# A transformer block in 32 attention steps: heads and scores change places at the start of a step

## The chip, the cores and the metric

The kernel runs on the 8 cores of one Trainium2 chip. Each core works alone on its eighth of the batch, with its own copy of the weights; the cores exchange nothing. The metric is the device time in microseconds (us) of the slowest core. Below, TensorE (PE in the profile) does matrix products and transposes, VectorE (DVE) and ScalarE (ACT) work element by element and are the two that read the products' results here, GpSimd (POOL) splits weights and normalises, and SyncE (SP) issues the loads and stores. PEld is the loading of TensorE's stationary operand.

## The reference

For 128 sequences of 64 tokens of 128 features, with a context of 64 tokens of 96 features each:

```python
h = _ln(x, g1, be1);  x = _attn(h, h, Wq1, Wk1, Wv1, Wo1, bo1) + x
h = _ln(x, g2, be2);  x = _attn(h, context, Wq2, Wk2, Wv2, Wo2, bo2) + x
h = _ln(x, g3, be3);  a, gate = halves of (h @ Wp + bp)
x = a * gelu(gate) @ W2 + b2 + x

def _attn(x, ctx, Wq, Wk, Wv, Wo, bo):          # 16 heads of 64
    q, k, v = x @ Wq, ctx @ Wk, ctx @ Wv
    attn = softmax(q k^T / 8)                   # for each sequence and head
    return (attn v) @ Wo + bo
```

## The kernel before, in words

A core has 16 sequences, 1024 tokens, as 8 pairs of sequences (128 tokens). The two attentions are done in 4 groups of 4 pairs each (two groups for the self attention, two for the cross attention), and each group in 8 steps: a step `s` is one pair of sequences and 8 of the 16 heads (a "half"). So there are 32 steps, 0 to 31, and then the feed-forward part. All order is written out by hand: every engine has its own loop over the steps, and semaphores join them. An engine runs its instructions in the order of its loop.

The work on one step `s` is a chain over three engines:

- `scores(s)` on TensorE: 16 products of 64 by 64 (32 records in the trace) into `scores_ps`, line 663.
- `less_max(s)` on VectorE: the row maximum (line 508), then scores less maximum into `probs` (line 511), which frees `scores_ps` (`sub_done`).
- `exp(s)` on ScalarE (line 399), then `normalise(s)` on VectorE: row sum (line 517), reciprocal, product (line 521).
- One step later, `turn(s)` on TensorE: four transposes into `turn_ps` (line 677), and `probsT_copy(s)` on ScalarE, which copies them to `probsT` (line 394).
- Two steps later, `heads(s)` on TensorE: 16 products of `probsT` with the values into `heads_ps` (line 690). Then `heads_high(s)` on ScalarE rounds them to `heads_hi` (line 405), and `heads_low(s)` on VectorE takes the rest, `heads_lo` (line 528), which frees `heads_ps`.

Beside that chain TensorE makes, in each step, projections for later steps, each of three products (high by high, high by low, low by high; lines 600 to 602) into one of two buffers `proj_ps`, from which ScalarE copies them (line 389): two key or query projections of 512 columns in steps 0 to 23, four of 256 columns in steps 24 and 25, two of 256 in steps 26 to 29, none in 30 and 31, and always the values `v(s)`. A projection waits until the buffer that it takes has been copied. Some steps have output projections (also lines 600 to 602, into `sum_ps`): one chunk in steps 5 to 8, 13 to 16 and 21 to 24, four in 9, 17 and 25, and four of half the columns in 28, 30 and 31. Steps 10, 18, 26 and 31 end with the transposes of a finished sum (`sum_turn`, line 718), steps 1, 12, 20 and 28 with those of a layer norm (`ln_turn`, line 616). Both write `turn_ps` and so wait for `probsT_copy(s - 1)`. In the step after an `ln_turn`, ScalarE first does the two layer norm copies of `ln_out` (lines 373 and 376).

TensorE's loop is in the listing below. ScalarE's, which the change leaves alone, is this:

```python
if s - 1 in LN_TURN_AT:
    ln_out(LN_TURN_AT[s - 1])
if s >= 2:
    heads_high(s - 2)
units = next_units(s)
for unit in units[:len(units) // 2]:
    proj_copy(unit)
exp(s)
for unit in units[len(units) // 2:]:
    proj_copy(unit)
if s >= 1:
    probsT_copy(s - 1)
proj_copy(("v", s, 0, None))
```

The waits that matter: `scores(s)` waits for `sub_done` of step `s - 1` and for the queries; `heads(s)` for `probsT_copy(s)`, for the copy of the values and for `heads_low(s - 1)`; `turn(s)` for the product of `normalise(s)`; `heads_low(s)` for `heads_high(s)`.

Of the kernel before, what the change touches and what calls it, by code (L numbers as in the profile page):

```python
# [56 lines left out]
def next_units(s):  # L57

    half = s // 4 + 1
    if half < HALVES - 1:  # L60
        first = 4 * (half % 2) + 2 * (s % 2)
        return [("k" if s % 4 < 2 else "q", half // 2, c, None) for c in (first, first + 1)]
    if s in (LAST_STEP, LAST_STEP + 1):
        return [("kq"[s - LAST_STEP], LAST, HCH + c, 0) for c in range(HCH)]
    if s < LAST_STEP + 6:
        n = s - LAST_STEP - 2
        return [("kq"[n // 2], LAST, HCH + 2 * (n % 2) + c, 1) for c in (0, 1)]
    return []
# [34 lines left out]
def f32(ap):  # L103
    return ap.bitcast(F32)


def wait(eng, sem, value):

    if value > 0:
        eng.wait_ge(sem, value)  # L110


def step_of(s):

    G = s // GSTEPS
    return (G // GROUPS, G % GROUPS) + (BY_DUO if G == LAST else BY_HALF)[s % GSTEPS]


def half_of(s):
    return 2 * (s // GSTEPS) + step_of(s)[3]  # L120


def block_kernel(nc, x, ctxT, wq, wk, wv, wo, bo, wp, bp, w2, b2, ln_g, ln_b, out):
    with ExitStack() as stack:
# [85 lines left out]
        def norm_cols(k):  # L210
            _, g, first, n = NORMS[k]
            return slice(g * GTOK + first * P, g * GTOK + (first + n) * P)
# [253 lines left out]
        def _(dve):  # L466
# [5 lines left out]
            def ln_stats(k):  # L472
                _, g, first, n = NORMS[k]
                before = Z_AFTER[k] - n
                wait(dve, z_done, before)
                for i in range(first, first + n):
                    if k == 0 and i % 2 == 0:
                        dve.wait_ge(x_loaded[i // 2], 16)
                    if k == 1 and i == 0:
                        dve.wait_ge(x_loaded[2], 16)  # L480
                    if k >= 2 and i == first:
                        dve.wait_ge(res_done, k - 1)
                    dve.bn_stats(stats[:, i, :], xs[:, g * GPAIRS + i, :]).then_inc(raw_stat, 1)
                for i in range(first, first + n):
                    dve.wait_ge(raw_stat, before + i - first + 1)
                    aggr = dve.bn_aggr(mean_var[:, i, :], stats[:, i, :])  # L486
                aggr.then_inc(stat_done, 1)
# [15 lines left out]
            def less_max(s):  # L503
                sc = scores_ps[:, :, 0:4 * SEQ].rearrange("p r (g k) -> p r g k", k=SEQ)
                e = probs[:, s % 2, :, :].rearrange("p (r j) (b k) -> p r (j b) k", r=2, k=SEQ)
                top = row_max[:, s % 2, :].rearrange("p (r g) -> p r g", r=2)
                dve.wait_ge(scores_full, s + 1)
                dve.tensor_reduce(top, sc, AX_X, ALU.max).then_inc(max_done, 1)  # L508
                dve.wait_ge(max_done, s + 1)
                wait(dve, turn_full, s - 1)  # L510
                dve.tensor_tensor(e, sc, top.unsqueeze(3).to_broadcast([P, 2, 4, SEQ]), ALU.subtract)\  # L511
                    .then_inc(sub_done, 1)

            def normalise(s):
                e = probs[:, s % 2, :, :].rearrange("p h (b k) -> p (h b) k", k=SEQ)
                dve.wait_ge(exp_done, s + 1)
                dve.tensor_reduce(row_sum[:, s % 2, :], e, AX_X, ALU.add).then_inc(norm_sum_done, 1)  # L517
                dve.wait_ge(norm_sum_done, s + 1)
                dve.reciprocal(row_inv[:, s % 2, :], row_sum[:, s % 2, :]).then_inc(inv_done, 1)
                dve.wait_ge(inv_done, s + 1)  # L520
                dve.tensor_tensor(e, e, row_inv[:, s % 2, :].unsqueeze(2).to_broadcast([P, 8, SEQ]), ALU.mult)\  # L521
                    .then_inc(probs_done, 1)

            def heads_low(s):
                half, i = half_of(s), step_of(s)[2]
                dve.wait_ge(heads_hi_done, s + 1)
                cols = slice(i * P, (i + 1) * P)
                dve.tensor_tensor(heads_lo[:, half % 2, :, cols].rearrange("p c (b q) -> p b c q", q=SEQ),  # L528
                                  heads_ps[:, :, 0:4 * SEQ].rearrange("p b (c q) -> p b c q", q=SEQ),
                                  f32(heads_hi[:, half % 2, :, cols]).rearrange("p c (b q) -> p b c q", q=SEQ),  # L530
                                  ALU.subtract).then_inc(heads_lo_done, 1)

            def add_residual(m):
                G, first, n = SUMS[m]
                pairs = slice(G % 2 * GPAIRS + first, G % 2 * GPAIRS + first + n)
                dve.wait_ge(sum_turned, m + 1)
                dve.wait_ge(z_done, Z_AFTER[G])
                dve.tensor_tensor(xs[:, pairs, :], turn_ps[:, first:first + n, :], xs[:, pairs, :], ALU.add)\  # L538
                    .then_inc(res_done, 1)
# [21 lines left out]
            for s in range(STEPS):  # L561
                if s - 1 in SUM_TURN_AT:
                    add_residual(SUM_TURN_AT[s - 1])
                less_max(s)
                if s >= 2:
                    heads_low(s - 2)
                if s - 1 in SUM_TURN_AT:
                    ln_stats(SUM_TURN_AT[s - 1] + 2)
                normalise(s)
# [24 lines left out]
        def _(pe):  # L594
# [56 lines left out]
            def scores(s):  # L651

                a, g, i, half = step_of(s)
                by_duo = s >= LAST_STEP and half == 1
                pe.wait_ge(proj_done, NTH["q", s // GSTEPS, HCH * half + HCH - 1, i // 2 if by_duo else None] + 1)
                wait(pe, sub_done, s)
                for j in (0, 1):
                    for b in (0, 1):
                        cols = slice(i * P + b * SEQ, i * P + (b + 1) * SEQ)
                        for c in (0, 1):  # L660
                            for r in (0, 1):
                                rows, chunk = slice(r * DH, (r + 1) * DH), half * HCH + 2 * j + c
                                mm = pe.matmul(scores_ps[c * SEQ:(c + 1) * SEQ, r,  # L663
                                                         (2 * j + b) * SEQ:(2 * j + b + 1) * SEQ],
                                               queries[rows, chunk, cols], keys[rows, chunk, cols], start=True,
                                               stop=True)
                mm.then_inc(scores_full, 1)
# [12 lines left out]
            def heads(s):  # L680

                pe.wait_ge(probsT_done, s + 1)
                pe.wait_ge(proj_done, NTH["v", s, 0, None] + 1)
                wait(pe, heads_lo_done, s)
                for j in (0, 1):
                    for c in (0, 1):
                        for r in (0, 1):
                            for b in (0, 1):
                                rows, head = slice(b * SEQ, (b + 1) * SEQ), 2 * (2 * j + c) + r
                                mm = pe.matmul(heads_ps[r * DH:(r + 1) * DH, b,  # L690
                                                        (2 * j + c) * SEQ:(2 * j + c + 1) * SEQ],
                                               vals[rows, s % 2, head * DH:(head + 1) * DH],
                                               probsT[rows, 2 * r + j, c * SEQ:(c + 1) * SEQ], start=True,
                                               stop=True)
                mm.then_inc(heads_full, 1)
# [57 lines left out]
            for unit in FIRST_UNITS:  # L753
                proj(unit)
            for s in range(STEPS):
                scores(s)
                if s >= 2:
                    heads(s - 2)
                for unit in next_units(s):
                    proj(unit)  # L760
                if s >= 1:
                    turn(s - 1)
                proj(("v", s, 0, None))
                for chunk in OUT_AT.get(s, ()):
                    output(*chunk)
                if s in SUM_TURN_AT:
                    sum_turn(SUM_TURN_AT[s])
                if s in LN_TURN_AT:
                    ln_turn(LN_TURN_AT[s])
# [66 lines left out]
```

## Time and profile before

| what | value |
|---|---|
| time, median of 3 runs | 198.61 us (198.19 to 198.78) |
| the profiled execution | 198.28 us |
| its span on the slowest core, first to last instruction | 196.5 us |
| spans of the eight cores | 194.0 to 196.5 us |
| TensorE products busy | 181.0 us, 92% of the span |
| weight loads busy | 148.8 us, 76% |
| VectorE busy | 136.8 us, 70% |
| ScalarE busy | 127.7 us, 65% |
| GpSimd busy | 65.6 us, 33% |

The profile is of core 0, the slowest. The profiled execution took 1.8 us more than its span, which lies around the first and last instructions. TensorE's products are pipelined, so that their records overlap; the distance between the starts of two pieces of work says more than the sum of their durations.

### The profile page before, as it was taken

The page shows a single profiled execution, that of the slowest core. Times are in us where ns is not written, and L with a number is a line of the kernel's source. Part 1 is how long each engine was busy: PE and PEld are TensorE (multiplying, and loading weights), DVE is VectorE, ACT ScalarE, POOL GpSimd, SP SyncE. Part 2 cuts the span into 40 slices and gives each one's busy share as a digit, 9 for nine tenths or more (in the row PEclk, how much of TensorE's full clock was granted, in tenths as well). Part 3 has the DMA queues.
Part 4 walks back from the last instruction along what each step waited for, and adds up shares of the span by engine and source line. Part 5 has one row for each costly group of instructions (what it writes and reads, how often), then busy time and mean ns, then how long its engine had stood idle before and what let it go on. Part 6 is the DMA issues. An engine that isn't in the chain of part 4 may idle for free.

```text
span 196.5 us, 6757 instructions; the slowest of 8 cores (194.0 to 196.5 us)
## 1 busy us (share of the span) xinstructions
PE 181.0 (92%) x2852; PEld 148.8 (76%) x2852; DVE 136.8 (70%) x279; ACT 127.7 (65%) x242; POOL 65.6 (33%) x113
## 2 busy tenths in 40 slices
PE   6968989999999998999999989999989999698991
PEld 6944768787787786877777868788878877598991
DVE  1380768988784798788838988877399898348450
ACT  3286588876765768767756787777466875574330
POOL 1209519155555026555400356400004900315000
PEclk9999999999999999999999999999999999999999
DMA  4996170300000000000000000000000000000101
GB/s 99 275 248 180 40 220 0 112 5 3 0 5 0 3 3 0 3 3 3 2 3 0 5 3 0 3 3 0 3 3 2 3 3 3 0 0 5 53 13 43
DMA packets 3822, 6.67 MB, mean 34 GB/s; under 512 B 944, under 2 KB 2352, under 8 KB 3792
## 3 DMA queue, kind: packets, MB, share of 16 engines
q1 hardware_dynamic: 3504, 6.23, 11.4%
q8 instruction: 23, 0.38, 0.8%
q14 instruction: 7, 0.06, 0.1%
q10 hardware_dynamic: 288, 0.00, 0.1%
HBM read 5.71 MB, written 0.52 MB: 32 GB/s over the span
## 4 chain that ended last, share of the span: by engine, by line
PE 64%; DVE 15%; ACT 7%; issue 5%; DMA 5%; SPq 1%; POOL 0%; ACTq 0%; DVEq 0%
PE proj_ps L600 11%; PE proj_ps L601 8%; PE proj_ps L602 8%; PE scores_ps L663 7%; PE heads_ps L690 5%; DMA wv_raw<-in_wv 5%; PE turn_ps L677 5%; PE sum_ps L600 4%; PE sum_ps L602 4%; PE sum_ps L601 4%; DVE row_max L508 3%; PE heads_ps L745 3%; DVE probs L511 3%; DVE row_sum L517 2%; ACT keys L389 2%
## 5 line engine op out<-in xcount | busy, mean ns | idle before, releaser
L508 DVE TENSOR_REDUCE row_max<-scores_ps 128x8 f32<-128x512 f32 x32 | 22.1, 689 | 21.2 <-PE scores_ps L663 21.2
L405 ACT ACTIVATE heads_hi<-heads_ps 128x512 fp32r<-128x512 f32 x32 | 19.1, 596 | 24.9 <-PE heads_ps L690 24.9
L517 DVE TENSOR_REDUCE row_sum<-probs 128x8 f32<-128x512 f32 x32 | 21.9, 683 | 10.3 <-ACT probs L399 9.4
L663 PEld LDWEIGHTS scores_ps<-keys,queries 64*64 64x64 f32 x1024 | 17.8, 134 | 10.8 <-issue 5.5
L528 DVE TENSOR_TENSOR heads_lo<-heads_ps,heads_hi 128x512 fp32r<-128x512 f32 x32 | 21.8, 681 | 4.3 <-ACT heads_hi L405 4.3
L275 POOL TENSOR_TENSOR var_eps<-mean_var,eps_sb 128x4 f32<-128x4 f32 (+1 forms) x7 | 1.4, 201 | 67.8 <-DVE mean_var L486 67.8
L389 ACT ACTIVATE keys<-proj_ps 128x512 f32<-128x512 f32 (+1 forms) x36 | 19.4, 545 | 5.6 <-PE proj_ps L602 5.3
L521 DVE TENSOR_TENSOR probs<-probs,row_inv 128x512 f32<-128x512 f32 x32 | 22.2, 695 | 1.1
L511 DVE TENSOR_TENSOR probs<-scores_ps,row_max 128x512 f32<-128x512 f32 x32 | 22.1, 692 | 1.1
L663 PE MATMUL scores_ps<-keys,queries 64*64 64x64 f32 x1024 | 22.2, 224 | 0.7 <-ACT queries L389 0.7
L399 ACT ACTIVATE probs<-probs 128x512 f32<-128x512 f32 x32 | 20.0, 625 | 3.7 <-DVE probs L511 3.6
L389 ACT ACTIVATE queries<-proj_ps 128x512 f32<-128x512 f32 (+1 forms) x36 | 19.6, 548 | 3.9 <-PE proj_ps L602 3.7
L677 PE MATMUL turn_ps<-ident,probs 128*128 128x128 f32 x128 | 19.4, 273 | 2.2 <-DVE xs L538 1.9
L690 PE MATMUL heads_ps<-probsT,vals 64*64 64x64 f32 x1024 | 20.8, 219 | 0.0
L677 PEld LDWEIGHTS turn_ps<-ident,probs 128*128 128x128 f32 x128 | 15.4, 140 | 5.9 <-issue 2.0
L389 ACT ACTIVATE vals<-proj_ps 128x512 f32<-128x512 f32 x32 | 19.4, 605 | 0.2
L394 ACT ACTIVATE probsT<-turn_ps 128x512 f32<-128x512 f32 x32 | 19.1, 596 | 0.5 <-PE turn_ps L677 0.4
L690 PEld LDWEIGHTS heads_ps<-probsT,vals 64*64 64x64 f32 x1024 | 18.0, 135 | 0.3 <-issue 0.2
L600 PE MATMUL proj_ps<-h_hi,wq_hi 128*128 128x512 f32 (+1 forms) x36 | 15.2, 421 | 0.1
L600 PE MATMUL sum_ps<-heads_hi,wo_hi 128*128 128x512 f32 (+1 forms) x40 | 14.2, 354 | 0.4 <-DVE heads_lo L528 0.4
L286 POOL TENSOR_SCALAR z<-xs,mean_var,rstd 128x128 f32<-128x128 f32 x18 | 14.2, 798 | 0.5
L602 PE MATMUL sum_ps<-heads_hi,wo_lo 128*128 128x512 f32 (+1 forms) x40 | 14.0, 351 | 0.0
(112 smaller groups left out, 400.4 us busy)
## 6 DMA issues: line engine op xcount, KB each, us to landing
wq_raw<-in_wq SPq DMA_DIRECT2D x2, 512.0 KB, 7.1
wo_raw<-in_wo SPq DMA_DIRECT2D x2, 512.0 KB, 8.2
wk_raw<-in_wk SPq DMA_DIRECT2D x1, 512.0 KB, 6.7
wv_raw<-in_wv SPq DMA_DIRECT2D x1, 512.0 KB, 9.4
wp_raw<-in_wp SPq DMA_DIRECT2D x1, 512.0 KB, 6.0
out_y<-xs SPq DMA_DIRECT2D x8, 64.0 KB, 1.5
c_raw<-in_ctxT SPq DMA_DIRECT2D x1, 384.0 KB, 10.7
wk_raw<-in_wk SPq DMA_DIRECT2D x1, 384.0 KB, 8.0
```

The costliest lines, as they stand in the source:

```text
L389: act.activation(dst, src, ACT.Copy).then_inc(proj_done, 1)
L508: dve.tensor_reduce(top, sc, AX_X, ALU.max).then_inc(max_done, 1)
L511: dve.tensor_tensor(e, sc, top.unsqueeze(3).to_broadcast([P, 2, 4, SEQ]), ALU.subtract)\
L517: dve.tensor_reduce(row_sum[:, s % 2, :], e, AX_X, ALU.add).then_inc(norm_sum_done, 1)
L521: dve.tensor_tensor(e, e, row_inv[:, s % 2, :].unsqueeze(2).to_broadcast([P, 8, SEQ]), ALU.mult)\
L528: dve.tensor_tensor(heads_lo[:, half % 2, :, cols].rearrange("p c (b q) -> p b c q", q=SEQ), heads_ps[:, :, 0:4 * SEQ].rearrange("p b (c q ...
L600: pe.matmul(dst, l_hi, r_hi, start=start, stop=False)
L601: pe.matmul(dst, l_hi, r_lo, start=False, stop=False)
L602: return pe.matmul(dst, l_lo, r_hi, start=False, stop=stop)
L663: mm = pe.matmul(scores_ps[c * SEQ:(c + 1) * SEQ, r, (2 * j + b) * SEQ:(2 * j + b + 1) * SEQ], queries[rows, chunk, cols], keys[rows, chun ...
L677: mm = pe.transpose(turn_ps[:, m, :], probs[:, s % 2, m, :], ident[:, :])
L690: mm = pe.matmul(heads_ps[r * DH:(r + 1) * DH, b, (2 * j + c) * SEQ:(2 * j + c + 1) * SEQ], vals[rows, s % 2, head * DH:(head + 1) * DH], ...
```

## The change

TensorE's loop now has `heads(s - 2)` ahead of `scores(s)` in each step, and VectorE's loop has `heads_low(s - 2)` ahead of `less_max(s)`. Nothing else is changed; ScalarE's, GpSimd's and SyncE's programs are the same.

```diff
@@ VectorE
             for s in range(STEPS):
                 if s - 1 in SUM_TURN_AT:
                     add_residual(SUM_TURN_AT[s - 1])
-                less_max(s)
                 if s >= 2:
                     heads_low(s - 2)
+                less_max(s)
                 if s - 1 in SUM_TURN_AT:
                     ln_stats(SUM_TURN_AT[s - 1] + 2)
                 normalise(s)
@@ TensorE
             for s in range(STEPS):
-                scores(s)
                 if s >= 2:
                     heads(s - 2)
+                scores(s)
                 for unit in next_units(s):
                     proj(unit)
                 if s >= 1:
```

On TensorE, step 3 before, from its first instruction on; in brackets are the semaphores that an instruction waits for.

```order
L663 MATMUL scores_ps<-keys,queries 64x64 [waits sub_done,proj_done]
L663 MATMUL scores_ps<-keys,queries 64x64 x15
L690 MATMUL heads_ps<-probsT,vals 64x64 [waits heads_lo_done,proj_done,probsT_done]
L690 MATMUL heads_ps<-probsT,vals 64x64 x15
L600 MATMUL proj_ps<-h_hi,wq_hi 128x512 [waits proj_done]
```

The same place in the changed kernel:

```order
L690 MATMUL heads_ps<-probsT,vals 64x64 [waits heads_lo_done,proj_done,probsT_done]
L690 MATMUL heads_ps<-probsT,vals 64x64 x15
L663 MATMUL scores_ps<-keys,queries 64x64 [waits sub_done,proj_done]
L663 MATMUL scores_ps<-keys,queries 64x64 x15
L600 MATMUL proj_ps<-h_hi,wq_hi 128x512 [waits proj_done]
```

The 16 products of `heads(1)`, with their waits, have moved ahead of the 16 of `scores(3)`; the projections behind them stand where they stood.

On VectorE, one step before (`max_done`, `norm_sum_done` and `inv_done` are VectorE's own, `exp_done` and `heads_hi_done` are ScalarE's):

```order
L508 TENSOR_REDUCE row_max<-scores_ps 128x8 [waits scores_full]
L511 TENSOR_TENSOR probs<-scores_ps,row_max 128x512 [waits turn_full,max_done]
L528 TENSOR_TENSOR heads_lo<-heads_ps,heads_hi 128x2x4x64 [waits heads_hi_done]
L517 TENSOR_REDUCE row_sum<-probs 128x8 [waits exp_done]
L519 RECIPROCAL row_inv<-row_sum 128x8 [waits norm_sum_done]
L521 TENSOR_TENSOR probs<-probs,row_inv 128x512 [waits inv_done]
```

The same step in the changed kernel:

```order
L528 TENSOR_TENSOR heads_lo<-heads_ps,heads_hi 128x2x4x64 [waits heads_hi_done]
L508 TENSOR_REDUCE row_max<-scores_ps 128x8 [waits scores_full]
L511 TENSOR_TENSOR probs<-scores_ps,row_max 128x512 [waits turn_full,max_done]
L517 TENSOR_REDUCE row_sum<-probs 128x8 [waits exp_done]
L519 RECIPROCAL row_inv<-row_sum 128x8 [waits norm_sum_done]
L521 TENSOR_TENSOR probs<-probs,row_inv 128x512 [waits inv_done]
```

The low part of the heads, with its wait for ScalarE, has moved from behind the subtraction to ahead of the maximum; the row sum, which waits for `exp`, now follows the subtraction directly.

## Rows read from the trace of the kernel before

**Rows 1.** The page's head: span of the slowest core.

```profile
span 196.5 us, 6757 instructions; the slowest of 8 cores (194.0 to 196.5 us)
```

**Rows 2.** Stretches: start:end, length, busy us of each engine (records), PEclk, DMA.

```profile
10.00:14.00 4.00, 2.22 (x10) 1.45 (x9) 3.05 (x6) 3.72 (x6) 0.00 (x0) 1.00 0.90 241
34.98:38.80 3.82, 3.82 (x79) 3.03 (x78) 3.47 (x7) 3.18 (x7) 0.05 (x1) 1.00 0.49 143
56.88:63.50 6.62, 6.62 (x91) 5.28 (x90) 3.94 (x7) 3.34 (x7) 3.80 (x8) 1.00 0.00 0
129.53:141.49 11.96, 11.72 (x183) 9.68 (x182) 7.49 (x13) 7.24 (x17) 0.00 (x0) 1.00 0.01 3
```

**Rows 3.** Waits of ScalarE: us in total, times, longest.

```profile
ACT heads_hi L405 <- PE heads_ps L690: 24.9, 28, 1.6
```

**Rows 4.** Timeline, step 4 on ScalarE and VectorE: start, duration, engine, line.

```profile
37.57 0.62 ACT L399 ACTIVATE probs<-probs 128x512 f32<-128x512 f32 x1
38.09 0.59 ACT L389 ACTIVATE keys<-proj_ps 128x512 f32<-128x512 f32 x1
38.57 0.60 ACT L394 ACTIVATE probsT<-turn_ps 128x512 f32<-128x512 f32 x1
...
38.23 0.69 DVE L517 TENSOR_REDUCE row_sum<-probs 128x8 f32<-128x512 f32 x1 [0.25 <-ACT probs L399]
...
39.79 0.68 DVE L508 TENSOR_REDUCE row_max<-scores_ps 128x8 f32<-128x512 f32 x1
```

**Rows 5.** Timeline behind the loop: heads of step 30, then those of step 31.

```profile
166.62 0.69 PE L690 MATMUL heads_ps<-probsT,vals 64*64 64x64 f32 x32
...
167.38 0.60 ACT L405 ACTIVATE heads_hi<-heads_ps 128x512 fp32r<-128x512 f32 x1 [1.62 <-PE heads_ps L690]
...
168.01 0.69 DVE L528 TENSOR_TENSOR heads_lo<-heads_ps,heads_hi 128x512 fp32r<-128x512 f32 x1 [1.54 <-ACT heads_hi L405]
168.62 0.41 DVE L538 TENSOR_TENSOR xs<-turn_ps,xs 128x256 f32<-128x256 f32 x1
...
171.93 0.60 ACT L405 ACTIVATE heads_hi<-heads_ps 128x512 fp32r<-128x512 f32 x1 [1.48 <-PE heads_ps L690]
...
172.63 0.69 DVE L528 TENSOR_TENSOR heads_lo<-heads_ps,heads_hi 128x512 fp32r<-128x512 f32 x1 [2.79 <-ACT heads_hi L405]
```

**Rows 6.** Timeline of VectorE and ScalarE in step 30.

```profile
159.03 0.68 DVE L508 TENSOR_REDUCE row_max<-scores_ps 128x8 f32<-128x512 f32 x1
...
159.75 0.69 DVE L511 TENSOR_TENSOR probs<-scores_ps,row_max 128x512 f32<-128x512 f32 x1
...
160.47 0.63 ACT L399 ACTIVATE probs<-probs 128x512 f32<-128x512 f32 x1 [0.80 <-DVE probs L511]
```

**Rows 7.** Timeline, end of step 12 (layer norm turned) and start of 13.

```profile
76.14 0.59 ACT L394 ACTIVATE probsT<-turn_ps 128x512 f32<-128x512 f32 x1
...
76.78 0.66 PE L616 MATMUL turn_ps<-ident,z 128*128 128x128 f32 x4 [0.67 <-ACT probsT L394]
77.37 0.69 PE L663 MATMUL scores_ps<-keys,queries 64*64 64x64 f32 x32
...
78.82 0.58 ACT L405 ACTIVATE heads_hi<-heads_ps 128x512 fp32r<-128x512 f32 x1
```

**Rows 8.** Timeline, end of step 10 (sum turned).

```profile
67.09 0.60 ACT L394 ACTIVATE probsT<-turn_ps 128x512 f32<-128x512 f32 x1
...
67.83 0.63 PE L718 MATMUL turn_ps<-ident,sum_sb 128*128 128x128 f32 x4 [0.44 <-ACT probsT L394]
```

**Rows 9.** Timeline of step 24: copies of the first two projections, third projection, values.

```profile
131.27 0.73 ACT L389 ACTIVATE keys<-proj_ps 128x256 f32<-128x256 f32 x2
...
131.71 0.38 PE L600 MATMUL proj_ps<-c_hi,wk_hi 96*128 96x256 f32 x1
...
132.88 0.48 PE L600 MATMUL proj_ps<-wv_hi,c_hi 96*128 96x512 f32 x1
```

**Rows 10.** Timeline: the first instruction of step 2 on TensorE.

```profile
27.34 0.69 PE L663 MATMUL scores_ps<-keys,queries 64*64 64x64 f32 x32
```

## The prediction

> **What bounds the kernel now.** I read the stretches first. From step 2 on TensorE is never short of work for long: in step 4, from one start of the scores to the next (34.98 to 38.80), it is busy 3.82 of 3.82 us, and in step 9 with its four output chunks 6.62 of 6.62 [rows 2]. So a step takes as long as TensorE's work in it, and whatever another engine does is free as long as it is done in time. VectorE has little to spare in the short steps, 3.47 of 3.82 us [rows 2]. The time falls from the slowest core's span, 196.5 us [rows 1].
>
> Then the waits. ScalarE waits 24.9 us in all for the heads, 28 times [rows 3]: it stands at `heads_high` until TensorE has done the scores and the heads. This is what the change makes earlier. It costs nothing today, since TensorE does not wait for it.
>
> Last the timeline, to see how near the results of a step come to their use. In step 4 ScalarE does `exp` at 37.57, the second projection copy at 38.09 and `probsT_copy` at 38.57 to 39.17 [rows 4]. The heads that need that copy are due at the start of the next step, 38.80 [rows 2]. In the kernel before the scores, which don't need it, stand there first and cover the gap.
>
> **The change part by part.** No instruction is added or removed and no transfer is touched; two groups change places on two engines. What counts is what each waits for in its new place.
>
> TensorE: `heads(s-2)` is now first in the step. It needs `probsT_copy(s-2)`, which in ScalarE's order stands behind `exp(s-1)`. Queued behind the waiting heads are `scores(s)` and all the rest of TensorE's step. A row shows that TensorE does not pass a waiting instruction: at the end of step 12 `ln_turn` stood 0.67 us for `probsT_copy`, and the scores behind it began only after it [rows 7].
>
> VectorE: `heads_low(s-2)` is now ahead of `less_max(s)`. It needs `heads_high(s-2)`, hence `heads(s-2)`. Queued behind it are maximum and subtraction, and behind those, on ScalarE, `exp(s)`.
>
> Together they close a ring that runs once around in every step: heads(s-2), heads_high, heads_low, maximum, subtraction, exp(s), second projection copy, probsT_copy(s-1), heads(s-1). Before, the ring was open at two places: the maximum did not wait for the heads, and the scores did not wait for `probsT`. Its length, from start to start:
>
> - heads to heads_high 0.76 (166.62 to 167.38, heads behind other work, as they will be) [rows 5];
> - heads_high to heads_low 0.63 and 0.70; I take 0.66 [rows 5];
> - heads_low to the next VectorE operation 0.61 [rows 5];
> - maximum to subtraction 0.72, and subtraction to a waiting exp 0.72 [rows 6];
> - exp to the second copy 0.52, and that to probsT_copy 0.48 [rows 4];
> - probsT_copy to TensorE's next product 0.64 or 0.74 [rows 7, 8]; I take 0.69.
>
> That is 0.76 + 0.66 + 0.61 + 0.72 + 0.72 + 0.52 + 0.48 + 0.69 = **5.16 us**, and 5.08 to 5.25 with the ends of the two uncertain terms. The maximum's own wait for the scores does not add to it: the heads take 0.69 us and the scores behind them as long [rows 5, 10], so the scores are there about 1.4 us after the heads' start, and VectorE reaches the maximum only 2.03 us after it (0.76 + 0.66 + 0.61). A step of the changed kernel takes 5.16 us or TensorE's own work, whichever is longer. Four output chunks make 6.62 - 3.82 = 2.80 us, one 0.70, so a step with one has 4.52 us of work, and only steps 9 and 17 have more than the ring, 6.62 us each. Steps with a turn, a layer norm copy or other projection widths change the ring:
>
> - Turns (10, 12, 18, 20, and 26, 28 below): the transposes wait for probsT_copy (0.64) and take 0.59 until the next product [rows 7], and the heads follow without a wait of their own: 5.16 - 0.69 + 0.64 + 0.59 = 5.70.
> - After a layer norm turn (2, 13, 21): ScalarE does `ln_out` first, and heads_high starts 78.82 - 77.37 = 1.45 behind TensorE's first instruction of the step, not 0.76 [rows 7]: 5.16 + 0.69 = 5.85.
> - Steps 24 and 25: the values take a buffer whose copy stands right behind `exp`. exp is at 3.47 in the ring, the copy at 3.99, and TensorE goes on 0.44 after such a copy starts (131.27 to 131.71): 4.43, where the values stood 132.88 - 129.53 = 3.35 into the step [rows 2, 9]. Each is 1.08 longer, both together 11.96 + 2.16 = 14.12 (11.96 is their stretch now [rows 2]).
> - Steps 26 to 29 copy half as many columns: between 5.16 and, with no copy at all, 4.68; I take 4.92. With turn (26, 28) 5.46, with ln_out (29) 5.61.
> - Step 30 has no copy: 4.68. Step 31 the same with two transposes more, about 0.30: 4.98.
>
> From the start of step 2 to heads(30) that makes 3 x 5.85 + 13 x 5.16 (steps 3 to 8, 11, 14 to 16, 19, 22, 23) + 2 x 6.62 + 4 x 5.70 + 14.12 + 2 x 5.46 + 4.92 + 5.61 + 4.68 + 4.98 = 165.9 us. It takes 166.62 - 27.34 = 139.28 us now [rows 5, 10]. The difference is **+26.6 us**.
>
> What is given back: the tail behind heads(30) has the same order and the same waits; nothing. ScalarE's 24.9 us of waiting at `heads_high` only move to another of its instructions. GpSimd's splits and the loads lie steps ahead of their use and move with the steps. VectorE's own work no longer decides: its own way round, worked out under the second rival, is shorter than the ring.
>
> The sum stands against the profiled execution: 198.28 + 26.6 = **224.9 us**, which is 26.3 us above the median of 198.61. The ring's own bounds, 5.08 to 5.25 in about 28 steps, are -2.2 and +2.5 us, the half-width copies another 1.0 each way: 221.5 to 228.5.
>
> **The rivals.**
>
> 1. *No slower: the ring doesn't close, because TensorE lets the scores past the waiting heads.* Then it would work as before, and the time would be 198.3. The same would come of a ring shorter than the shortest step's work, 3.82 us; that is the point from which it decides. Against it stands the 0.67 us wait with the scores idle behind it [rows 7]. The Trainium skill says in "TensorE: Matmul & The Clock Gate", Part 3, that weight loads may be pulled ahead of running matmuls but that matmuls start and end in program order; by that this rival is out, and the trace agrees in that one wait. 3 in 100.
>
> 2. *A much smaller loss: only VectorE's own order binds.* If `probsT_copy` were never late, VectorE's way round would be heads_low 0.61, maximum 0.72, subtraction 0.72 [rows 5, 6], exp 38.23 - 37.57 = 0.66 and normalising 39.79 - 38.23 = 1.56 [rows 4]: 4.27 us. Only steps of less than that would grow: 2, 3, 4, 11 and 19 by 0.45, and of the last ones 27, 29 and 30, by not more than 1.2 each; together 2.3 to 6, so 200.5 to 204. For it speaks that VectorE is nearly full in short steps; against it ScalarE's order, in which `exp` stands ahead of `probsT_copy` in every step. 5 in 100.
>
> 3. *More than the ring: waits that do not overlap.* If each of the ring's handovers (six between engines) cost 0.05 us more than in the rows, where a queue was sometimes ready ahead, 28 steps would add 8.4 us: 233. 7 in 100.
>
> 4. *The clock.* In a ring step TensorE would stand about 1.3 of 5.16 us (5.16 less 3.82). The granted clock stayed at 1.00, the 2.4 GHz level, in a stretch in which TensorE was busy 2.22 of 4.00 us [rows 2], so I do not expect it to fall. If it fell to 1.2 GHz in all of the loop, a short step's 3.82 us would become up to 7.64, 2.5 us more than the ring in some 28 steps: about 295 us. The Trainium skill says in "TensorE: Matmul & The Clock Gate", Part 1, that idle stretches of TensorE bring its clock to the lower level; the stretch named has idle time and kept the upper one. 3 in 100.
>
> **How the numbers follow.** The ring as worked out has 82 in 100; its own range is 221.5 to 228.5. I widen it on both sides, as an error in one handover counts in 28 steps, and take in a part of the third rival: 217 to 232. Below it lie the first two rivals, above it the fourth and half of the third. A measurement of this kernel can tell about 0.3% from no change, 0.6 us. Faster than that 0.01, within it 0.02, slower 0.97.
>
> **What the changed profile would show.** TensorE waits ahead of line 690 for ScalarE's line 394, in more than 20 steps, about 1.3 us in a step without output (5.16 less 3.82) and 0.6 in one with one chunk (5.16 less 4.52); steps 9 and 17 keep 6.6 us. From heads to heads there are 5.1 to 5.3 us in steps 3 to 8. ScalarE waits ahead of `exp` for VectorE's line 511, and VectorE ahead of line 528 for line 405 instead of ahead of line 508. TensorE's clock stays at 1.00. I am wrong if TensorE's heads don't wait, if steps 3 and 4 stay near 3.8 us, or if the wait names something else than line 394, the low heads of the step before for instance.

## The result, and the profile after

The changed kernel takes **225.78 us** (median of 4 runs, 225.43 to 226.06), the kernel before 198.4 us on the same chip (198.19 to 198.78). The ratio is 1.138, with an interval of 1.135 to 1.141. Forecast were 224.9 us and a range of 217 to 232. Executions in a slower state, in which one die runs at a lower clock or the time lies more than 1.5% above the fastest of the same kernel, are left out of all times given here.

The page's head, of the profiled execution (225.43 us), which answers to [rows 1]; then busy time by engine, with its share of the span and the count of instructions:

```profile
span 223.4 us, 6757 instructions; the slowest of 8 cores (221.0 to 223.4 us)
...
PE 186.1 (83%) x2852; PEld 151.7 (68%) x2852; DVE 137.9 (62%) x279; ACT 130.1 (58%) x242; POOL 64.6 (29%) x113
```

The same instructions stand in a span that is 26.9 us longer, and TensorE's share has gone from 92% to 83%. So the loss is waiting. The view of waits says at what (the slowest core, 5; the figures are the total in us, how often, the longest):

```profile
DVE heads_lo L528 <- ACT heads_hi L405: 36.7, 32, 4.3
ACT probs L399 <- DVE probs L511: 30.8, 31, 2.1
...
PE heads_ps L690 <- ACT probsT L394: 17.4, 18, 2.2
ACT heads_hi L405 <- PE heads_ps L690: 13.8, 24, 3.0
DVE row_max L508 <- PE scores_ps L663: 6.5, 1, 6.5
PE turn_ps L718 <- ACT probsT L394: 5.2, 4, 1.8
...
PE turn_ps L616 <- ACT probsT L394: 3.6, 4, 1.2
```

TensorE now waits for line 394 in front of the heads and of both kinds of turn. VectorE waits in front of the low heads, ScalarE in front of `exp`. ScalarE's wait for the heads, 24.9 us before [rows 3], is down to 13.8. Only one row of waiting for the scores is left on VectorE, the first step's.

The timeline of one ordinary step, from heads to heads (columns: start, duration, engine, line, operation, tiles, and in brackets the idle time ahead with its releaser). It answers to [rows 4]. The heads that open three late steps and the first turn of the tail stand with it:

```profile
39.50 0.69 PE L690 MATMUL heads_ps<-probsT,vals 64*64 64x64 f32 x32 [1.20 <-ACT probsT L394]
...
40.26 0.60 ACT L405 ACTIVATE heads_hi<-heads_ps 128x512 fp32r<-128x512 f32 x1 [0.33 <-PE heads_ps L690]
...
40.89 0.69 DVE L528 TENSOR_TENSOR heads_lo<-heads_ps,heads_hi 128x512 fp32r<-128x512 f32 x1 [0.74 <-ACT heads_hi L405]
...
41.50 0.68 DVE L508 TENSOR_REDUCE row_max<-scores_ps 128x8 f32<-128x512 f32 x1
...
42.21 0.69 DVE L511 TENSOR_TENSOR probs<-scores_ps,row_max 128x512 f32<-128x512 f32 x1
...
42.94 0.63 ACT L399 ACTIVATE probs<-probs 128x512 f32<-128x512 f32 x1 [0.76 <-DVE probs L511]
...
43.48 0.58 ACT L389 ACTIVATE keys<-proj_ps 128x512 f32<-128x512 f32 x1
...
43.95 0.59 ACT L394 ACTIVATE probsT<-turn_ps 128x512 f32<-128x512 f32 x1
...
44.59 0.69 PE L690 MATMUL heads_ps<-probsT,vals 64*64 64x64 f32 x32 [1.21 <-ACT probsT L394]
...
183.77 1.14 PE L690 MATMUL heads_ps<-probsT,vals 64*64 64x64 f32 x32 [2.22 <-ACT probsT L394]
...
188.97 0.69 PE L690 MATMUL heads_ps<-probsT,vals 64*64 64x64 f32 x32
...
194.00 0.69 PE L690 MATMUL heads_ps<-probsT,vals 64*64 64x64 f32 x32
...
196.56 0.63 PE L677 MATMUL turn_ps<-ident,probs 128*128 128x128 f32 x4 [1.86 <-DVE xs L538]
```

Read from row to row, each instruction starts because the one above it has ended or has left its engine: 0.76, 0.63, 0.61, 0.71, 0.73, 0.54, 0.47 and 0.64, together 5.09 us. TensorE stands 1.20 of them.

The stretches (bounds, length, busy time of PE, PEld, DVE, ACT and POOL with their counts, granted clock, DMA share, GB/s), which answer to [rows 2]:

```profile
14.00:16.00 2.00, 2.00 (x5) 1.53 (x5) 0.75 (x7) 1.01 (x2) 1.09 (x2) 0.50 1.03 242
39.50:44.59 5.09, 3.88 (x77) 3.03 (x77) 3.55 (x7) 3.28 (x7) 0.00 (x0) 1.00 0.18 70
183.77:188.97 5.20, 5.20 (x84) 4.81 (x84) 3.47 (x6) 2.35 (x5) 0.00 (x0) 0.70 0.01 3
196.90:199.70 2.80, 2.80 (x19) 2.58 (x20) 0.32 (x3) 0.60 (x1) 2.22 (x4) 0.54 0.00 0
```

An ordinary step has the ring's length, not TensorE's work, and the clock stays at 1.00 in it. In the three other stretches it is 0.50, 0.70 and 0.54: more on them below.

### The profile page after: what moved, and what is told of

Read it like the earlier page. It is cut to its first block, busy times and chain, and to the rows that moved or that the text cites. A ratio compares the mean times of both kernels' runs of the same rounds, so it can differ in the third digit from the quotient of the medians.

```text
span 223.4 us, 6757 instructions; the slowest of 8 cores (221.0 to 223.4 us)
## 1 busy us (share of the span) xinstructions
PE 186.1 (83%) x2852; PEld 151.7 (68%) x2852; DVE 137.9 (62%) x279; ACT 130.1 (58%) x242; POOL 64.6 (29%) x113
## 4 chain that ended last, share of the span: by engine, by line
PE 38%; ACT 22%; DVE 19%; issue 15%; DMA 3%; ACTq 0%; POOL 0%; SPq 0%; DVEq 0%
PE heads_ps L690 10%; DVE probs L511 8%; DVE row_max L508 8%; ACT heads_hi L405 7%; ACT probsT L394 6%; PE proj_ps L600 5%; ACT queries L389 4%; PE proj_ps L601 4%; PE proj_ps L602 4%; DMA wk_raw<-in_wk 3%; ACT keys L389 3%; PE heads_ps L745 3%; PE sum_ps L600 2%; PE sum_ps L602 2%; PE sum_ps L601 2%
## 5 line engine op out<-in xcount | busy, mean ns | idle before, releaser
L690 PEld LDWEIGHTS heads_ps<-probsT,vals 64*64 64x64 f32 x1024 | 18.6, 139 | 28.5 <-ACT probsT L394 25.3
L690 PE MATMUL heads_ps<-probsT,vals 64*64 64x64 f32 x1024 | 23.1, 230 | 17.4 <-ACT probsT L394 17.4
L405 ACT ACTIVATE heads_hi<-heads_ps 128x512 fp32r<-128x512 f32 x32 | 19.0, 595 | 13.9 <-PE heads_ps L690 13.8
L521 DVE TENSOR_TENSOR probs<-probs,row_inv 128x512 f32<-128x512 f32 x32 | 22.7, 709 | 1.1
L663 PE MATMUL scores_ps<-keys,queries 64*64 64x64 f32 x1024 | 21.2, 221 | 0.7 <-ACT queries L389 0.7
L663 PEld LDWEIGHTS scores_ps<-keys,queries 64*64 64x64 f32 x1024 | 18.4, 138 | 1.5 <-ACT queries L389 1.1
```

What stands on the lines that cost most here:

```text
L405: act.activation(heads_hi[:, half % 2, :, i * P:(i + 1) * P].rearrange("p c (b q) -> p b c q", q=SEQ), heads_ps[:, :, 0:4 * SEQ].rearrange ...
L663: mm = pe.matmul(scores_ps[c * SEQ:(c + 1) * SEQ, r, (2 * j + b) * SEQ:(2 * j + b + 1) * SEQ], queries[rows, chunk, cols], keys[rows, chun ...
L690: mm = pe.matmul(heads_ps[r * DH:(r + 1) * DH, b, (2 * j + c) * SEQ:(2 * j + c + 1) * SEQ], vals[rows, s % 2, head * DH:(head + 1) * DH], ...
```

## The experiments

Three questions were open. Does the ring need both halves of the change? Is ScalarE's order, `exp` ahead of `probsT_copy`, the link that binds? And can what was learnt of that link help the kernel before? The first four kernels shared a chip and five runs of the kernel before (median 198.42 us), the other four another chip and twenty (198.03). The ratios are to those runs, with a 95% interval in brackets; they are not quotients of the medians.

**1. VectorE's half alone.** TensorE keeps the scores first.

```diff
-                less_max(s)
                 if s >= 2:
                     heads_low(s - 2)
+                less_max(s)
```

> The kernel before with VectorE's half of the change alone: the low heads ahead of the maximum; TensorE begins its steps with the scores as before. Theory of the ring: the ring (heads, heads_high, heads_low, maximum, subtraction, exp, second copy, probsT_copy, next heads) is closed by VectorE's order by itself, since the scores ahead of the heads are no link of it. Steps without a turn stay at 5.10 us from heads to heads, the turn steps 10, 18 and 26 are about 0.5 us longer than in the changed kernel (the scores now stand between the turn and the heads), steps 24 and 25 too: 228 us (226 to 230), as slow as the whole change or a little slower. Rival A, TensorE's new place for the heads is what costs, because the scores covered the wait for probsT: then this half costs little, 198 to 204 us. Rival B, both halves cost about half each: 212 us.

Measured: 229.79 us (228.82 to 230.5), ratio 1.160 (1.150 to 1.170). From the timeline of its slowest core, 4:

```profile
34.20 0.69 PE L690 MATMUL heads_ps<-probsT,vals 64*64 64x64 f32 x32 [0.85 <-ACT probsT L394]
...
38.81 0.69 PE L663 MATMUL scores_ps<-keys,queries 64*64 64x64 f32 x32 [1.18 <-ACT queries L389]
...
39.32 0.67 PE L690 MATMUL heads_ps<-probsT,vals 64*64 64x64 f32 x32
...
44.39 0.69 PE L690 MATMUL heads_ps<-probsT,vals 64*64 64x64 f32 x32 [0.85 <-ACT probsT L394]
...
76.59 0.63 PE L718 MATMUL turn_ps<-ident,sum_sb 128*128 128x128 f32 x4 [1.76 <-ACT probsT L394]
...
77.15 0.69 PE L663 MATMUL scores_ps<-keys,queries 64*64 64x64 f32 x32
...
77.66 0.53 PE L690 MATMUL heads_ps<-probsT,vals 64*64 64x64 f32 x24
```

The step is 5.12 us long (34.20 to 39.32): the whole ring is there without TensorE's half. In this step it runs through the scores, which wait for the queries' copy that ScalarE makes behind `exp`, just ahead of `probsT_copy`. The next step, 5.07 us long, ends with the link that was named: the heads wait for line 394. In turn steps the scores stand between the transposes and the heads, another 0.51 us (77.15 to 77.66). So VectorE's order alone costs all of the loss, and with it in place TensorE's half gives about 4 us back.

**2. TensorE's half alone.** VectorE keeps the maximum first.

```diff
-                scores(s)
                 if s >= 2:
                     heads(s - 2)
+                scores(s)
```

> The kernel before with TensorE's half alone: heads first in each step; VectorE takes the maximum first as before. Theory of the ring: the ring now goes from the heads over the scores behind them (0.52) to the maximum (0.72), subtraction (0.72), exp (0.73), second copy (0.54), probsT_copy (0.48) and the next heads (0.64): 4.35 us instead of 5.10, so only the shortest steps grow: 2, 3, 4, 11 and 19 by 0.53 each, 26, 27 and 29 by 0.5 to 1.0, 24 and 25 by 0.3, the others by less than 0.2: 204 us (202 to 206). Rival A, the heads' wait on TensorE is the cost: 220 to 226 us. Rival B, half each: 212 us.

Measured: 204.64 us (203.11 to 206.11), ratio 1.033 (1.024 to 1.043). Its core 0, which kept a clock of 1.000:

```profile
34.87 0.69 PE L690 MATMUL heads_ps<-probsT,vals 64*64 64x64 f32 x32 [0.45 <-ACT probsT L394]
...
35.39 0.65 PE L663 MATMUL scores_ps<-keys,queries 64*64 64x64 f32 x32
...
36.10 0.69 DVE L508 TENSOR_REDUCE row_max<-scores_ps 128x8 f32<-128x512 f32 x1 [0.57 <-PE scores_ps L663]
...
39.21 0.40 PE L690 MATMUL heads_ps<-probsT,vals 64*64 64x64 f32 x12 [0.45 <-ACT probsT L394]
```

This is another, shorter ring of 4.34 us: heads, the scores behind them, maximum, subtraction, `exp`, the copies, heads. The high and low heads are not in it. It is longer than the 3.82 us of a short step [rows 2] and shorter than the 4.52 of a step with one output chunk, so mainly the short ones grow.

**3. `probsT_copy` ahead of `exp`.** Both halves, and on ScalarE:

```diff
+                if s >= 1:
+                    probsT_copy(s - 1)
                 exp(s)
                 for unit in units[len(units) // 2:]:
                     proj_copy(unit)
-                if s >= 1:
-                    probsT_copy(s - 1)
```

> The changed kernel, with one edit on ScalarE: probsT_copy(s-1) stands ahead of exp(s) and not behind the second projection copy. That cuts the ring between exp and probsT_copy and leaves the order on TensorE and VectorE as changed. Theory of the ring: the heads no longer wait, and what is left is VectorE's own way round, 4.27 us from the rows (0.61, 0.71, 0.73, exp to row sum 0.66, row sum to the next low heads 1.56); steps with one chunk go back to TensorE's 4.52, steps 24 and 25 stay about 1 us longer because the copy behind exp stays late: 204 us (201 to 207). Rival, the low heads on VectorE are slow by themselves, whatever ScalarE's order: 222 to 226 us.

Measured: 208.51 and 209.33 us (two runs), ratio 1.055 (1.044 to 1.066). The heads' wait for line 394 is gone from the list of waits, so the link is the one that was named. The time is some 5 us above the expectation. One place of the loss, in step 24 of core 2, from the timeline:

```profile
136.96 0.80 PE L600 MATMUL proj_ps<-wv_hi,c_hi 96*128 96x512 f32 x1 [1.48 <-ACT keys L389]
```

and that step as a stretch:

```profile
131.88:139.82 7.94, 6.34 (x88) 4.82 (x87) 4.90 (x9) 4.35 (x10) 0.00 (x0) 0.82 0.01 2
```

In steps 24 and 25 the values take a buffer whose copy stands behind `exp`. With `probsT_copy` in front, `exp` is later, and TensorE stands 1.48 us on every core. On cores 1, 2 and 4 the clock falls behind that wait: here 0.82 over the step, with the values' first product at 0.80 us. Core 6, which kept 1.000, takes 6.68 us for the step.

**4. `probsT_copy` directly behind `exp`.** Both halves, and in steps with two projections ScalarE copies `probsT` ahead of the second of them:

```diff
                 exp(s)
-                for unit in units[len(units) // 2:]:
-                    proj_copy(unit)
+                late = units[len(units) // 2:]
+                if len(units) > 2:
+                    for unit in late:
+                        proj_copy(unit)
                 if s >= 1:
                     probsT_copy(s - 1)
+                if len(units) <= 2:
+                    for unit in late:
+                        proj_copy(unit)
```

> The changed kernel, with probsT_copy(s-1) directly behind exp(s) and the second projection copy behind it (only in steps with two projections; steps 24 and 25 as they were). That takes one link, 0.48 us, out of the ring and leaves it closed. Theory of the ring: 0.48 less in each of the 20 full steps that it bounds (2 to 8, 10 to 16, 18 to 23) and about 0.24 in 26 to 29: 10.6 us less than the changed kernel, 215 us (213 to 217). Rival, the steps are bound by something that this link is not part of (VectorE's low heads, a transfer, the clock): no less than 224 us.

Measured: 214.87 us (214.04 to 215.05), ratio 1.084 (1.077 to 1.091). The timeline of its slowest core, 7 (the heads are line 695 here):

```profile
36.55 0.69 PE L695 MATMUL heads_ps<-probsT,vals 64*64 64x64 f32 x32 [0.77 <-ACT probsT L394]
...
41.21 0.69 PE L695 MATMUL heads_ps<-probsT,vals 64*64 64x64 f32 x32 [0.75 <-ACT probsT L394]
```

The ring is 4.66 us, shorter by about the 0.48 of the copy taken out of it. This prices the ring by one of its links: 0.44 us less in a step moved the time by some 11 us, the worth of about 25 steps.

**5. The same link in the kernel before.** The old order on TensorE and VectorE; in the turn steps (1, 10, 12, 18, 20, 26, 28) ScalarE does `probsT_copy` directly behind `exp`.

```diff
+                late = units[len(units) // 2:]
+                turned = s in SUM_TURN_AT or s in LN_TURN_AT
+                if not turned:
+                    for unit in late:
+                        proj_copy(unit)
                 if s >= 1:
                     probsT_copy(s - 1)
+                if turned:
+                    for unit in late:
+                        proj_copy(unit)
```

> The kernel before, with TensorE's and VectorE's order untouched and one edit on ScalarE: in the steps that end with a turn (1, 10, 12, 18, 20, 26, 28) probsT_copy stands directly behind exp, and the second projection copy behind it. If probsT_copy's place behind that copy is what TensorE waits for at the turns of the kernel before (0.96, 0.44, 0.67, 0.45, 0.67 and 0.54 us), the waits of steps 1, 10, 18 and 26 shrink by 0.44 to 0.48 each; those of 12 and 20 hardly, since the normalised rows of GpSimd end there at the same time: 1.4 to 1.9 us faster than before, a ratio of 0.990 to 0.993. Rival, the turns wait for something else that came at the same time: no change (0.998 to 1.002).

Measured: 197.44 us (median of 11 runs), ratio 0.995 (0.991 to 0.999), a smaller gain than expected. In the view of waits of its core 1, this is what is left of both kinds of turn waiting for line 394 (lines 622 and 724 here):

```profile
PE turn_ps L622 <- ACT probsT L394: 1.1, 3, 0.5
...
PE turn_ps L724 <- ACT probsT L394: 0.3, 1, 0.3
```

On core 1 of the kernel before these rows stand at 2.3 and 1.4 us, so 2.3 us of waiting are gone. Over all runs, the cores with a mean clock of 0.999 or more have a median span of 192.6 us against 194.0, a gain as expected. The slowest core, which sets the time, had a clock of 0.983 in five of the 11 runs, against three of 20 at 0.983 or less in the kernel before; why more often was not found.

**6. TensorE's tail in another order.** The kernel before, with the gate projection ahead of the last transposes, to cover their wait for the residual:

```diff
             heads(STEPS - 2)
-            turn(STEPS - 1)
             gate_and_up(0, 0)
+            turn(STEPS - 1)
             heads(STEPS - 1)
```

> The kernel before, with one edit in the tail of TensorE's program: the first gate and up projections stand ahead of the last turn, not behind it, so that TensorE works through most of its 1.87 us wait for the residual. The heads of step 31 come about 0.6 us earlier. If the low granted clock that several cores show right behind that wait (0.86 in the stretch from 170 to 180 us on cores 2 and 3) comes from it, it goes too, and up to 1.7 us more with it: 0.6 to 2.3 us faster, a ratio of 0.988 to 0.997. Rival, the clock falls there whatever TensorE does ahead of it: 0.997.

Measured: 197.3 us, ratio 0.993 (0.989 to 0.997). The row of that turn on its core 1, where 1.87 us stood before (last section):

```profile
171.16 0.63 PE L677 MATMUL turn_ps<-ident,probs 128*128 128x128 f32 x4 [0.24 <-DVE xs L538]
```

Over all runs, the cores with a clock of 0.999 or more have a median span of 193.3 us against 194.0, about the 0.6 us expected without the clock. How many cores keep that clock is in the last section.

**7. Both of these.**

> The kernel before with both edits, ScalarE's in the turn steps and TensorE's in the tail. If they are independent, their gains add: 2.0 to 4.2 us faster than before, a ratio of 0.979 to 0.990. Rival, one of them moves the wait of the other: no better than the better of the two.

Measured: 195.23 us (median of 5 runs, 194.29 to 196.05), ratio 0.982 (0.977 to 0.988). This is faster than both kernels of the case. The gains add: the cores with a clock of 0.999 or more are 2.1 us shorter (191.9 against 194.0), where the two edits alone brought 1.4 and 0.7. Its page's head, and from the view of the cores one of the seven that keep the full clock and the one that doesn't:

```profile
span 193.3 us, 6757 instructions; the slowest of 8 cores (191.8 to 193.3 us)
```

```profile
core 0: 192.2 us, clock 1.000
core 1: 193.3 us, clock 0.991
```

**8. Experiment 3 without steps 24 and 25.** There ScalarE keeps `exp` ahead of `probsT_copy`:

```diff
+                first = len(units) <= 2
+                if first and s >= 1:
+                    probsT_copy(s - 1)
                 exp(s)
                 for unit in units[len(units) // 2:]:
                     proj_copy(unit)
-                if s >= 1:
+                if not first:
                     probsT_copy(s - 1)
```

> The changed kernel with probsT_copy ahead of exp as in the earlier run, but in steps 24 and 25 in its old place. That run was about 5 us slower than expected. Theory: its excess is in steps 24 and 25 (7.9 and 9.0 us where the changed kernel has 6.0 and 8.1), where the values wait for a copy that stands behind exp, which now stands behind probsT_copy, and where the clock fell behind that wait: with the old order there 2.8 us less than that run, 206 us (205 to 207.5). Rival, the excess is spread over the steps: no less than 208 us.

Measured: 206.9 us (206.68 to 207.62), ratio 1.042 (1.036 to 1.048). So steps 24 and 25 cost experiment 3 about 2 us by the medians, though the intervals of the two ratios overlap. The traces bear it out: the two steps take 14.10 us here on core 1, 15.46 in experiment 3 on core 6, which kept its clock, and 16.91 on core 2, which didn't. What remains above experiment 2 shows on core 1, which has a clock of 1.000 as core 0 there and a span of 201.8 against 198.8 us. Step 12 of the timeline, from heads to heads (heads are line 693, scores 666, the layer norm's transposes 619):

```profile
72.71 0.69 PE L693 MATMUL heads_ps<-probsT,vals 64*64 64x64 f32 x32
...
74.05 0.69 PE L666 MATMUL scores_ps<-keys,queries 64*64 64x64 f32 x32 [0.64 <-ACT queries L389]
...
78.57 0.33 PE L619 MATMUL turn_ps<-ident,z 128*128 128x128 f32 x1 [0.45 <-POOL z L286]
78.83 0.69 PE L693 MATMUL heads_ps<-probsT,vals 64*64 64x64 f32 x32
```

It takes 6.12 us where experiment 2's takes 5.10 (heads at 73.23 and 78.33 there). The scores wait for queries copied behind a later `exp`, and the last transpose for GpSimd. Step 20 is longer by 1.0 us in the same way, step 30 by 2.1, where the scores wait 1.12 us for queries, step 28 by 1.3, and steps 24 and 25 by 1.5 together. Other steps are shorter, 26 and 29 by 0.9 each, and over the loop 3.2 us remain. That ScalarE's order is the reason for GpSimd's lateness too was not tried, and step 28 was not followed up.

## Why the prediction came out as it did

**The ring is there, and it is the one worked out.** 5.16 us were forecast for an ordinary step, and 5.09 to 5.10 stand between the heads of all of them from 34.40 to 64.98 us. From experiment 4, taking one link out makes it shorter by about that link.

**The step lengths, from start to start of line 690 on core 5 (us):**

| steps | forecast | measured |
|---|---|---|
| ordinary, 13 of them | 5.16 | 5.09 to 5.10 |
| behind a layer norm turn: 2, 13, 21 | 5.85 | 5.77, 5.77, 5.76 |
| four output chunks: 9, 17 | 6.62 | 6.61, 6.63 |
| turns: 10, 12, 18, 20 | 5.70 | 5.74, 5.68, 5.74, 5.68 |
| 24 and 25 | 14.12 | 14.08 |
| 26, 28 | 5.46 | 5.53, 5.46 |
| 27 and 29 | 4.92 and 5.61 | 4.88 and 5.56 |
| 30 | 4.68 | **5.20** |
| 31 | 4.98 | 5.03 |
| step 2 to heads(30) | 165.9 | 165.37 |

Before, that stretch took 139.28 us [rows 5, 10], so the loop brings 26.1 of the span's 26.9 us.

**What failed: "TensorE's clock stays at 1.00".** It does in the ordinary steps of core 5, as the stretch named in the forecast had suggested [rows 2]. But behind the 2.22 us that TensorE stands ahead of step 30, the granted clock is 0.70 in the step, its heads take 1.14 us instead of 0.69, and the step is 0.52 us longer than forecast. Cores 1, 3 and 6 show the same (5.31 to 5.35 us). On cores 0, 2, 4 and 7 the clock stays at 1.00 behind the same wait, and the step takes 4.60 to 4.61 us. Core 0, its heads and the stretch of the step:

```profile
183.20 0.69 PE L690 MATMUL heads_ps<-probsT,vals 64*64 64x64 f32 x32 [2.23 <-ACT probsT L394]
```

```profile
183.20:187.81 4.61, 3.88 (x84) 3.47 (x84) 3.32 (x6) 2.20 (x5) 0.00 (x0) 1.00 0.02 4
```

These four lose the clock in other places: behind 1.7 us ahead of the heads of step 28 on cores 0, 4 and 7 (6.5 us for a step of 5.46), and behind 1.88 us ahead of those of step 3 on core 2 (5.41 for 5.10). So in this execution of the changed kernel every core meets the lower clock at least once in the loop, behind one of the long waits that the ring makes (and in its four runs no core has a mean clock above 0.992), while in the kernel before the clock is 1.00 all through the loop on all eight (30 to 165 us). The fourth rival asked only whether the whole loop would slow down, so this fell between the cases. The Trainium skill says in "TensorE: Matmul & The Clock Gate", Part 1, that TensorE without work falls to the lower of its two clocks; the row at 183.77 agrees (0.70 behind 2.22 us), the row of core 0 does not show it (1.00 behind 2.23). By these rows the longest single waits were the thing to look at, not the mean share of idle time.

That the loop still came out at the forecast length is in part luck. Core 2, which loses the clock only in step 3, takes 165.08 us for it, less than forecast, mainly because an ordinary step is 0.06 us shorter; the lower clock, which the forecast put at nothing, brings the eight cores to 165.1 to 166.4 us, around the 165.9 of the forecast.

**What failed: the tail "gives back nothing", and costs nothing.** The wait of 1.86 us at 196.56 is followed by a clock of 0.54, and from heads(30) to VectorE's last instruction the run takes 27.46 us where the kernel before took 26.05 on core 0. The kernel before has the same wait, and the clock falls behind it on three of its cores (2, 3 and 6; next section); in the changed kernel it does on all but core 3. Why on more of them, with the order in the tail unchanged, was not found. The last store is 1.9 us shorter (1.94 against 3.83), but the 3.83 stands on core 0 of the kernel before alone; the others, in both kernels, take 1.9 to 2.1. And step 2 begins at 28.63 instead of 27.34 [rows 10], behind a clock of 0.50 from 14 to 16 us; over the eight cores it begins between 26.1 and 28.4 before and between 26.2 and 28.6 after, so no effect of the change shows there. With 26.1 + 1.4 + 1.3 - 1.9 = 26.9, the losses ahead of and behind the loop, 2.7 us, are a little more than the shorter store and the half microsecond by which the loop stayed under its forecast. That they nearly cancel is the luck of the two cores that were compared.

**What failed: a sign, "in more than 20 steps".** The heads wait for line 394 in 18, for 1.20 us in an ordinary step without output and about 0.50 in one with one chunk. Of the 30 steps, heads behind a turn or behind four chunks have no wait of their own, as the forecast had it, which leaves 21; those of steps 25, 26 and 31 have none either.

**What failed in the wording: "before, the ring was open at two places".** Experiment 1 closes a ring of the same length with VectorE's half alone. The heads always waited for `probsT`, wherever the scores stood; only the maximum had not waited for the heads. TensorE's half closes a second, shorter ring of its own (4.34 us), which the longer one hides in the full change. The forecast of the sum was not hurt by this, but someone who had undone TensorE's half to save the kernel would have gained nothing.

**The rivals.** The first (the scores pass the waiting heads) is out: heads wait in 18 steps, scores behind them. The second (VectorE's way round, 4.27 us) was not reached; with the link to line 394 removed (experiment 3) a step with one chunk goes to 4.52 us, TensorE's own work, and steps 11 and 19 to 3.9. Nor were 4.27 us found there in the other short steps: 3 and 4 take 4.6 and 4.9, so what bounds these is not shown. The third (0.05 us more in each handover) is out with 5.10 against 5.16 us.

## What to carry to other kernels

When two blocks change places in loops that are ordered by hand, follow the chain from one iteration's block through every engine's queue until it comes back to itself, and add the distances from start to start: if that is more than the work of the fullest engine, it is the new time of an iteration. An instruction that must wait for another engine should not stand ahead of one that releases that engine, and each half of a change is a ring of its own to work out. Look apart at the longest single wait of TensorE, since its clock may fall behind it, and see whether work that is ready can be put in front of it, as in experiments 6 and 7.

## What the runs showed of the hardware that was not expected

Single waits of TensorE of 1.5 to 2.2 us were followed, on some cores and not on others, by the lower of the two clocks, 1.2 GHz: 1.48 us in experiment 3, 1.86 and 2.22 after the change. It is so in the kernel before, in its tail. Two of its cores, from the view of the cores:

```profile
core 1: 194.0 us, clock 1.000
core 2: 195.8 us, clock 0.991
```

the tail's first turn on core 2, from the timeline:

```profile
168.90 0.68 PE L677 MATMUL turn_ps<-ident,probs 128*128 128x128 f32 x4 [1.87 <-DVE xs L538]
```

and the stretch behind it:

```profile
170.00:172.00 2.00, 2.00 (x11) 1.84 (x9) 0.00 (x0) 0.21 (x1) 1.90 (x3) 0.50 0.00 0
```

The clock is at half there. The cores that kept 1.000 have spans of 194.0 to 194.7 us, those at 0.991 of 194.9 to 195.9. But the same wait stands on core 1, which kept the full clock behind it:

```profile
168.62 0.63 PE L677 MATMUL turn_ps<-ident,probs 128*128 128x128 f32 x4 [1.87 <-DVE xs L538]
```

```profile
168.00:172.00 4.00, 3.38 (x54) 3.21 (x55) 1.17 (x6) 2.18 (x5) 2.46 (x4) 1.00 0.00 0
```

So the length of the wait does not decide alone; what else does stays open. The waits of 1.2 us that come back in the short ring steps did not lower the clock (1.00 from 39.50 to 44.59). But the wait has a part in it: with the tail's wait cut to 0.24 us, 82 of 96 spans of cores in experiment 6 and 37 of 40 in experiment 7 have a mean clock of 0.999 or more, against 88 of 160 in the kernel before on that chip and 46 of 88 in experiment 5, which leaves that wait as it was.
